# Four conditioned sequence layers on one core: side pieces of the scan loop at other units

### What does this kernel compute?

```python
def step(h, xs):                       # layers 0 and 1
    dA_t, dBu_t, C_t = xs
    h = dA_t * h + dBu_t
    y = jnp.einsum('ben,bn->be', h, C_t)
    return (h, y)
...
att = jnp.einsum('bnhl,bmhl->bnmh', q, k)           # layer 2
att = jax.nn.softmax(att + (1.0 - mask) * -1000000.0, axis=2)
y = jnp.einsum('bnmh,bmhl->bnhl', att, v)
...
att = jnp.einsum('bnhd,bnhl->bhdl', k, v)           # layer 3
y = jnp.einsum('bnhd,bhdl->bnhl', q, att)
```

### What does the change do?

Other numbers in `PLACES` for every stage except `l2_tail`, and single numbers in `SPECIAL`. The number of pieces, their order within a stage, the instructions of each and their waits are as before. In the diff, cut to its core, a line of "..." stands for further lines of the same kind.

```diff
 PLACES = {
     "l0_in": {
-        "PE": (12, 15, 23, 28, 29, 34, 36, 41, 42, 42),
-        "ACT": (5, 11, 15, 27, 31, 40, 42),
+        "PE": (13, 15, 23, 28, 29, 36, 36, 41, 42, 42),
+        "ACT": (0, 12, 15, 27, 31, 38, 42),
         "DVE": (-1, 8, 11),
-        "SP": (-9, 38),
+        "SP": (-6, 39),
...
     "prep0": {
-        "PE": (46, 47, 49, 53, 60, 69, 70, 74),
-        "ACT": (48, 52, 55, 56, 59, 64, 64, 64, 68, 69, 70, 74),
+        "PE": (46, 47, 53, 54, 60, 70, 71, 74),
+        "ACT": (52, 54, 55, 55, 57, 64, 64, 64, 68, 70, 71, 74),
...
     "l0_post": {
-        "PE": (43, 46, 75, 76, 80, 82, 83, 86),
-        "DVE": (46, 76, 85),
+        "PE": (43, 45, 75, 76, 80, 82, 83, 88),
+        "DVE": (45, 77, 85),
...
     "l1_post": {
-        "PE": (1, 2, 3, 4, 6, 6, 8, 9, 12),
-        "ACT": (8,),
-        "DVE": (2, 3, 11),
+        "PE": (0, 2, 5, 5, 6, 6, 7, 9, 12),
+        "ACT": (7,),
+        "DVE": (2, 5, 11),
...
     "l1_in": {
-        "DVE": (-2, 6, 6, 13, 14, 15, 16, 21, 23, 23, 25),
+        "DVE": (-1, 6, 13, 13, 14, 15, 16, 20, 22, 23, 24),
...
     "l2a": {
-        "DVE": (46, 48, 58, 60, 63, 64, 70, 72, 74, 84, 89, 91, 95, 97),
+        "DVE": (46, 48, 58, 60, 63, 64, 70, 72, 74, 83, 87, 93, 95, 97),
...
     "l2b": {
-        "PE": (4, 7, 12, 13, 15, 19, 21, 22, 22, 26, 32, 32, 34, 34, 36, 36, 38, 39, 39),
-        "ACT": (7, 14, 20, 23, 25, 26, 32, 35, 38, 39),
-        "DVE": (29, 40),
+        "PE": (4, 8, 13, 14, 15, 20, 21, 22, 22, 27, 32, 32, 34, 34, 36, 38, 40, 41, 42),
+        "ACT": (8, 15, 19, 23, 25, 26, 32, 35, 40, 41),
+        "DVE": (32, 42),
     },
     "l2_tail": {
         "PE": (43, 44, 44, 45),
         "ACT": (42, 44),
         "DVE": (42, 43, 46),
     },
     "l3": {
-        "DVE": (46, 49, 55, 57, 66, 73, 74, 76, 77, 83, 93),
-        "SP": (15, 61, 91, 318),
+        "DVE": (46, 50, 55, 57, 66, 73, 74, 76, 78, 81, 91),
+        "SP": (25, 64, 100, 321),
...
     "l3_tail": {
-        "PE": (85, 86, 87, 99),
+        "PE": (84, 86, 88, 97),
...
 SPECIAL = {     # turns -1, 1, 14, 15 and 16: one to four numbers each
...
         "l1_post": {
-            "PE": (1, 2, 4, 6, 6, 6, 7, 8, 11),
+            "PE": (2, 2, 4, 6, 6, 6, 7, 8, 11),
...
         "l2b": {
-            "PE": (3, 4, 11, 13, 13, 19, 19, 24, 24, 28, 30, 31, 34, 34, 35, 38, 39, 40, 42),
+            "PE": (4, 4, 11, 13, 13, 19, 19, 24, 24, 28, 30, 31, 34, 34, 35, 38, 39, 40, 42),
```

More of the change, by code:

```diff
@@ L100 @@
     "l0_in": {
-        "PE": (12, 15, 23, 28, 29, 34, 36, 41, 42, 42),
-        "ACT": (5, 11, 15, 27, 31, 40, 42),
+        "PE": (13, 15, 23, 28, 29, 36, 36, 41, 42, 42),
+        "ACT": (0, 12, 15, 27, 31, 38, 42),
         "DVE": (-1, 8, 11),
-        "SP": (-9, 38),
+        "SP": (-6, 39),
     },
     "prep0": {
-        "PE": (46, 47, 49, 53, 60, 69, 70, 74),
-        "ACT": (48, 52, 55, 56, 59, 64, 64, 64, 68, 69, 70, 74),
-        "DVE": (59, 66, 67),
-        "SP": (58, 303),
+        "PE": (46, 47, 53, 54, 60, 70, 71, 74),
@@ L111 @@
+        "ACT": (52, 54, 55, 55, 57, 64, 64, 64, 68, 70, 71, 74),
+        "DVE": (59, 65, 67),
+        "SP": (55, 295),
     },
     "prep1": {
[L113 to L116, removed]
+        "PE": (46, 48, 66, 69, 78, 92, 95, 96),
+        "ACT": (61, 67, 72, 72, 76, 79, 80, 80, 95, 95, 95, 96),
+        "DVE": (78, 82, 90),
+        "SP": (101, 130),
     },
     "l0_mx": {
-        "PE": (88, 90, 92, 93, 96),
@@ L120 @@
-        "ACT": (92, 94, 145),
+        "PE": (88, 90, 93, 94, 96),
+        "ACT": (94, 95, 139),
     },
     "l0_post": {
-        "PE": (43, 46, 75, 76, 80, 82, 83, 86),
-        "DVE": (46, 76, 85),
+        "PE": (43, 45, 75, 76, 80, 82, 83, 88),
+        "DVE": (45, 77, 85),
     },
     "l1_post": {
-        "PE": (1, 2, 3, 4, 6, 6, 8, 9, 12),
-        "ACT": (8,),
-        "DVE": (2, 3, 11),
-        "SP": (-15, 155),
+        "PE": (0, 2, 5, 5, 6, 6, 7, 9, 12),
+        "ACT": (7,),
+        "DVE": (2, 5, 11),
@@ L131 @@
+        "SP": (-10, 152),
     },
     "l1_in": {
-        "PE": (6, 8, 10, 10, 16, 17, 25, 27, 28, 28, 31),
-        "ACT": (2, 11, 12, 20, 29, 31),
-        "DVE": (-2, 6, 6, 13, 14, 15, 16, 21, 23, 23, 25),
+        "PE": (6, 7, 10, 10, 16, 18, 24, 26, 28, 28, 31),
+        "ACT": (4, 10, 13, 20, 29, 31),
+        "DVE": (-1, 6, 13, 13, 14, 15, 16, 20, 22, 23, 24),
     },
     "prep2": {
-        "PE": (31, 32, 33, 34, 37, 43, 44, 46),
-        "ACT": (32, 33, 35, 36, 36, 40, 40, 41, 44, 44, 44, 45),
@@ L140 @@
-        "DVE": (38, 42, 43),
-        "SP": (52, 125),
+        "PE": (31, 32, 33, 34, 39, 43, 44, 46),
+        "ACT": (32, 34, 36, 36, 39, 41, 41, 41, 44, 44, 44, 45),
+        "DVE": (40, 42, 43),
+        "SP": (51, 119),
     },
     "l2a": {
-        "PE": (49, 50, 51, 54, 55, 57, 59, 61, 63, 66, 70, 72, 76, 85, 89, 91, 95),
-        "ACT": (46, 49, 57, 61),
-        "DVE": (46, 48, 58, 60, 63, 64, 70, 72, 74, 84, 89, 91, 95, 97),
-        "SP": (-18, 64),
+        "PE": (48, 49, 50, 53, 56, 57, 59, 61, 63, 66, 70, 72, 75, 84, 91, 93, 95),
@@ L148 @@
+        "ACT": (46, 48, 55, 61),
+        "DVE": (46, 48, 58, 60, 63, 64, 70, 72, 74, 83, 87, 93, 95, 97),
+        "SP": (-20, 62),
     },
     "l2b": {
-        "PE": (4, 7, 12, 13, 15, 19, 21, 22, 22, 26, 32, 32, 34, 34, 36, 36, 38, 39, 39),
-        "ACT": (7, 14, 20, 23, 25, 26, 32, 35, 38, 39),
-        "DVE": (29, 40),
+        "PE": (4, 8, 13, 14, 15, 20, 21, 22, 22, 27, 32, 32, 34, 34, 36, 38, 40, 41, 42),
+        "ACT": (8, 15, 19, 23, 25, 26, 32, 35, 40, 41),
+        "DVE": (32, 42),
@@ L159 @@
     "l3": {
-        "PE": (53, 54, 54, 55, 55, 64, 66, 68, 71, 72, 74),
-        "ACT": (46, 53, 59, 62, 68, 70, 72, 79),
-        "DVE": (46, 49, 55, 57, 66, 73, 74, 76, 77, 83, 93),
-        "SP": (15, 61, 91, 318),
+        "PE": (52, 54, 54, 55, 55, 64, 66, 68, 71, 72, 74),
+        "ACT": (47, 53, 61, 63, 67, 70, 72, 79),
+        "DVE": (46, 50, 55, 57, 66, 73, 74, 76, 78, 81, 91),
+        "SP": (25, 64, 100, 321),
     },
     "l3_tail": {
-        "PE": (85, 86, 87, 99),
+        "PE": (84, 86, 88, 97),
         "ACT": (86,),
@@ L183 @@
             "DVE": (56, 64, 66),
-            "SP": (50, 299),
+            "SP": (50, 301),
         },
@@ L241 @@
             "DVE": (78, 83, 86),
-            "SP": (90, 106),
+            "SP": (92, 106),
         },
@@ L311 @@
             "DVE": (46, 49, 55, 61, 63, 65, 70, 72, 74, 81, 83, 88, 95, 97),
-            "SP": (-28, 67),
+            "SP": (-27, 67),
         },
         "l2b": {
-            "PE": (3, 4, 11, 13, 13, 19, 19, 24, 24, 28, 30, 31, 34, 34, 35, 38, 39, 40, 42),
+            "PE": (4, 4, 11, 13, 13, 19, 19, 24, 24, 28, 30, 31, 34, 34, 35, 38, 39, 40, 42),
             "ACT": (3, 14, 17, 23, 27, 27, 32, 36, 39, 40),
@@ L327 @@
             "DVE": (51, 54, 56, 60, 69, 69, 73, 75, 76, 82, 91),
-            "SP": (31, 47, 93, 289),
+            "SP": (35, 47, 93, 289),
         },
@@ L376 @@
             "DVE": (51, 54, 56, 60, 69, 69, 73, 75, 76, 82, 91),
-            "SP": (31, 45, 93, 289),
+            "SP": (35, 45, 93, 289),
         },
```

### Where does the old version spend its time?

One profiled execution on the slowest core, in us unless ns is written; L12 is line 12 of the kernel. 1 busy time (PEld: TensorE's weight loads), 2 busy tenths in 40 slices (PEclk: granted clock), 3 DMA queues, 4 the chain that ended last, 5 costly groups with the idle time before them and its releaser, 6 DMA issues.

```text
span 3438.0 us, 63772 instructions
## 1 busy us (share of the span) xinstructions
PE 3071.5 (89%) x21758; PEld 2542.2 (74%) x21758; DVE 2680.5 (78%) x3450; ACT 2874.9 (84%) x6603; POOL 2668.5 (78%) x3086
## 2 busy tenths in 40 slices
PE   7577788999999999999999999999999999897875
PEld 3466677878787888878787878888887878774643
DVE  0376798979798989889797989898897979792631
ACT  1577889899999999999999999999999899883622
POOL 0296999989898988989898989888898979890600
PEclk8798999999999999999999999999999999997966
DMA  4122222222222222222222322222222222220100
GB/s 166 44 71 64 74 82 72 85 64 84 66 84 67 82 70 70 84 63 87 64 85 62 87 66 83 70 73 79 66 87 64 81 64 73 64 73 14 44 0 8
DMA packets 132289, 239.67 MB, mean 70 GB/s; under 512 B 15198, under 2 KB 30878, under 8 KB 131567
## 3 DMA queue, kind: packets, MB, share of 16 engines
q1 hardware_dynamic: 131968, 235.59, 22.6%
HBM read 230.45 MB, written 5.08 MB: 69 GB/s over the span
## 4 chain that ended last, share of the span: by engine, by line
PE 56%; ACT 16%; DVE 11%; POOL 8%; issue 6%; DMA 0%; POOLq 0%; DVEq 0%; ACTq 0%; SPq 0%
PE ps_b L933 12%; PE ps_y L961 12%; PE ps_v L1137 6%; ACT decay L999 5%; POOL g L1053 5%; DVE hst L1038 5%; PE ps_x L1649 4%; PE ps_x L1143 3%; ACT dbut L1009 3%; PE ps_x L1624 3%; PE ps_x L1137 3%; POOL dbut L1018 2%; PE ps_v L1143 2%; PE ps_x L1659 2%; PE ps_v L1188 2%
## 5 line engine op out<-in xcount | busy, mean ns | idle before, releaser
L1053 POOL TENSOR_TENSOR g<-hst,c_bc 128x512 f32<-128x512 f32 x1536 | 1972.4, 1284 | 375.9 <-PE ps_y L961 281.9
L1038 DVE TENSOR_TENSOR_SCAN hst<-decay,ps_b 128x512 f32<-128x512 f32 x1536 | 1820.4, 1209 | 305.7 <-PE ps_b L933 143.0
L999 ACT ACTIVATE decay<-delta,acoef 128x256 f32<-128x256 f32 x3072 | 1379.6, 499 | 25.3 <-DVE hst L1038 24.6
L933 PE MATMUL ps_b<-ident,dbut 128*128 128x128 f32 x6144 | 937.2, 275 | 135.4 <-DVE hst L1038 57.0
L961 PE MATMUL ps_y<-ident,g 128*128 128x128 f32 x6144 | 937.1, 275 | 29.8 <-ACT u L1344 14.8
L1018 POOL TENSOR_SCALAR dbut<-dut,bcm 128x256 f32<-128x256 f32 x1536 | 769.0, 501 | 201.0 <-ACT dut L1245 201.0
L933 PEld LDWEIGHTS ps_b<-ident,dbut 128*128 128x128 f32 x6144 | 700.9, 141 | 212.7 <-issue 117.5
L961 PEld LDWEIGHTS ps_y<-ident,g 128*128 128x128 f32 x6144 | 728.0, 141 | 151.5 <-issue 42.8
L1009 ACT ACTIVATE dbut<-dut,bcm 128x256 f32<-128x256 f32 x1536 | 768.6, 501 | 17.8 <-PE ps_b L933 14.7
L1649 PE MATMUL ps_x<-qT,kT 32*128 32x256 f32 x1024 | 158.4, 430 | 20.9 <-ACT pT L1702 19.3
L1702 ACT ACTIVATE pT<-ps_x 128x1024 f32<-128x1024 f32 x128 | 129.3, 1010 | 51.4 <-PE ps_x L1659 49.2
(11 more groups left out here) (195 smaller groups left out, 3703.6 us busy)
## 6 DMA issues: line engine op xcount, KB each, us to landing
c_bc<-c_rows SPq DMA_DIRECT2D x768, 256.0 KB, 3.1
ada_w<-in_ada_w_dram SPq DMA_DIRECT2D x1, 5120.0 KB
weights<-in_weights_dram SPq DMA_DIRECT2D x1, 4320.0 KB, 34.1
x<-in_x_dram SPq DMA_DIRECT2D x16, 256.0 KB, 4.0
rows_bc<-mod_rows SPq DMA_DIRECT2D x16, 256.0 KB, 3.9
gate<-mod_rows SPq DMA_DIRECT2D x32, 128.0 KB, 4.0
out_dram<-x SPq DMA_DIRECT2D x16, 256.0 KB, 2.2
wc<-in_wc_dram SPq DMA_DIRECT2D x1, 2048.0 KB, 21.1
```

The lines of the kernel that those rows point to most:

```text
L933: last = nc.tensor.matmul(ps_b[:, u % 2, e * T + t * P:e * T + (t + 1) * P], dbut[:, u % NDBU, t, e * P:(e + 1) * P], ident[:, :], is_tran ...
L999: last = nc.scalar.activation(decay[:, u % (DA_AHEAD + 2), e, :], delta[s][:, eb, :], ACT.Exp, scale=acoef[:, s, eb, n:n + 1])
L1038: nc.vector.tensor_tensor_scan(line(hst[:, u % NHST, :, :].rearrange("p e t -> p (e t)")), line(decay[:, u % (DA_AHEAD + 2), :, :].rearran ...
L1053: nc.gpsimd.tensor_tensor(g[:, u % NG, :, :], hst[:, u % NHST, :, :], c_bc[:, k % NCB * CHUNK + n % CHUNK, :].unsqueeze(1) .broadcast_to([ ...
```

### How long did it take before?

| | |
|---|---|
| median of three runs | 3442.08 us |
| profiled execution, own time | 3439.72 us |
| profiled execution, span | 3438.0 us |
| mean granted TensorE clock | 0.96 |
| TensorE busy | 3071.5 us, 89% |
| ScalarE busy | 2874.9 us, 84% |
| VectorE busy | 2680.5 us, 78% |
| GpSimd busy | 2668.5 us, 78% |
| DMA traffic | 239.67 MB, mean 70 GB/s |
| chain that ended last | TensorE 56%, ScalarE 16%, VectorE 11%, GpSimd 8%, issue 6% |

### What happened to the run time?

The kernel needs nearly the same time, 0.25% less.

The kernel after takes 3432.29 us (median of 13 runs, 3427.52 to 3439.54), the kernel before in the same series 3442.63 us (13 runs). The ratio is 0.9975, 95% interval 0.9966 to 0.9984: 0.25% faster, 10.3 us by the medians. The forecast was 3427 us with a range of 3408 to 3450.

What follows compares the result with a forecast made beforehand. TensorE was taken as the limit in the middle stretch. Two removed waits, 2.4 us a turn, make 29 us in twelve turns; half kept, 15 us, gives 3442 - 15 = 3427 us, range 3408 to 3450 us.

Steps and rivals of the forecast that it cites:

- TensorE is the engine nearest its limit, and a side piece that waits holds the scan up: Middle stretch: TensorE busy 191.86 and 192.10 of 200 us, in program order; placement can win at most 4% there.
- The wait for the gated multiply, 13.2 us in nine turns, goes: TensorE at unit 46 waits for L1405, behind three other VectorE pieces; moving both to 45 removes 13.2 us in nine turns.
- The wait at the end of the attention, 8.6 us in nine turns, goes and is gained too: TensorE closes at 39 a piece VectorE runs at 40; putting both at 42 removes 8.6 us in nine turns.
- The prediction's own way to a slower end: Unit 42 pieces delay TensorE at 43, scan wait (L1038) absorbs gains: about 3458 us; slower by over 0.2%, chance 0.18.
- Half of 29 us is kept, 15 us: Both waits give 2.4 us a turn, 29 us in twelve; ScalarE at 94% is next, so half, 15 us, is kept.
- The new units of the attention's end might cost TensorE 2 us a turn at unit 43: Reciprocals, norm statistics and ScalarE's norm piece meet in unit 42; TensorE at 43 waits about 2 us a turn.
- VectorE's wait for the transposes, 0.8 us a turn, goes: VectorE's wait for TensorE's transposes, 0.8 us a turn, also goes; no gain counted because VectorE has slack.

### Why the kernel became 0.25% faster, and where the prediction held

The main cause is one pair of numbers. In the general table (`PLACES`, turns 2 to 13) the gated multiply of layer 0 on VectorE (L1405), and TensorE's wait for it, went from unit 46 of the turn to unit 45. The multiply itself takes 0.66 us, but at unit 46 it stood behind a residual addition and two pairs of norm statistics, which held VectorE from 1296.98 to 1299.80 us in one turn of the profile before; TensorE, in order and with the scan's transposes behind it, stood still for 1.47 us. That move alone, in the kernel before, gives a ratio of 0.9970 (0.9960 to 0.9981); that move alone undone, in the kernel after, gives 1.0001 (0.9990 to 1.0011) and takes the whole gain away. Both ways the steady turn (the time for one element, mean of nine turns in the middle) changes by 0.9 us: 188.6 to 187.7 us in the kernel before, 187.2 to 188.0 us in the kernel after.

**TensorE is the engine nearest its limit, and a side piece that waits holds the scan up.** Right, for this wait. TensorE's busy time in 200 us of the middle rose from about 192 to about 194 us.

**The wait for the gated multiply, 13.2 us in nine turns, goes.** Right; it is in no list of the kernel after. But 5.0 us of it stood there for another reason: the same matmul then waits 0.6 us a turn for ScalarE's copy L1245, which had been hidden behind the longer wait. 13.2 - 5.0 = 8.2 us in nine turns is 0.9 us a turn, the change of the turn that was measured.

**The wait at the end of the attention, 8.6 us in nine turns, goes and is gained too.** This is the step that failed: the wait went, and nothing was gained. With TensorE's closing wait moved alone, from unit 39 to 41, the kernel took 1.0011 of the time before (0.9999 to 1.0022) and nine turns took 1697.1 us against 1697.0. The wait for L1751 is gone there, and TensorE waits 26.7 us for the scan (L1038) where it had waited 17.9: 8.8 us more for 8.6 less. The scan it waits for stands on VectorE behind the attention's reciprocals (L1744), which wait for TensorE's transposes (L1668) as before; TensorE was only early there. With both waits moved together in the kernel before the turn is 187.7 us, as with the gated multiply moved alone. So two waits in one list, of one engine and of 13.2 and 8.6 us, were worth 0.9 us a turn and nothing. The prediction's own way to a slower end had the gains taken up by the wait for the scan; for this wait that is what happened. In the new placement it was not tried apart.

**Half of 29 us is kept, 15 us.** The size came out near (10.3 us by the medians), and that was in part luck. The half was not worked out from a wait; it was laid over both together, and ScalarE, at 94%, was named as the next limit. In fact one kept 0.9 of its 1.5 us and the other none of its 1.0 us. Twelve turns at 0.9 us are 11 us.

**The other moves were not priced.** They matter twice. In the steady turn they give 0.5 us more (188.04 us with the gated multiply at 46 and all else new, against 188.56 before); which of them do was not tried. Against that, the new units of turns 2 and 3 make one multiply of VectorE (L1263, in turn 2) take 4.97 us in place of 1.47, and the stretch from element 1 to 2 (layer 1's SiLU of the one to that of the other) goes from 176.2 to 182.0 us; from element 12 to 13 another 1.5 us are lost. The end is that all the moved numbers, 127 of them, together give what one pair gives alone: 0.9975 for all, 0.9970 for the pair, with overlapping intervals. With turns 2 and 3 at their former units the stretch is back at 176.2 us, but the ratio, 0.9971 (0.9962 to 0.9981), can't be told from that of the full change.

**The new units of the attention's end might cost TensorE 2 us a turn at unit 43.** They didn't: the wait there (L1130 for the normalized rows) is 3.0 us in nine turns, 0.3 us a turn. But the units of the stages hang together. With the attention's pieces and the gated multiply back at their former units, and all else new, the kernel took 1.0092 of the time before, because the change had put the multiply-add L1252 at the unit that the attention's piece had left; TensorE then waited 1.7 us a turn for it.

**VectorE's wait for the transposes, 0.8 us a turn, goes.** Wrong: it is 7.2 us in nine turns before and after. It was given no price, as VectorE has slack. But this is the wait that the scan stands behind at the attention's end, and with TensorE's own closing wait moved alone it is that scan that TensorE waits for. No run takes this wait away, so what it costs isn't shown.

### What carries over to other kernels?

In a list of waits of an in-order engine, ask of each what the engine waits for next: where it soon waits for the main loop anyway, taking the first wait away only lengthens the second. Where a short piece on another engine is waited for, look at the timeline for what stands ahead of it on that engine at the same place; moving it ahead of those, by one slot, gave here by itself as much as the whole change, and the rest of the change without it gave nothing (1.0001). When several placements are changed together, undo them one at a time in the final kernel as well as doing them alone in the first: a piece moved into a slot that another piece had left makes both orders matter.

### What did the runs show of the hardware?

VectorE's multiply of two SBUF tensors (L1263, 128x1024 float32) stands at three places in a steady turn. At one it takes 1.20 to 1.22 us, and then the GpSimd multiply L1053 beside it takes 1.7 to 2.2 us in place of 1.27; at the other two it takes 1.45 to 1.81 us in most turns. But it takes 4.97, 4.96 and 4.95 us once in each of the three kernels whose turn 2 has all or most of the new units. In the profile after it began at 629.43, while GpSimd's L1053 ran until 629.48; five more GpSimd instructions followed without a pause, 629.47 to 633.33 us, each at its usual length, and the multiply ended 1.07 us behind them. So it seems to have made hardly any progress until GpSimd ran out of work. In the kernel before GpSimd had its next instruction ready as well: there the multiply, begun at 622.32, ended 1.10 us after L1053 did (622.69), and GpSimd's next instruction took 1.45 us in place of 0.48. What differs in the traces is the moment of the start: 0.36 us ahead of the next GpSimd instruction there, 0.01 to 0.04 us ahead of it in the three long cases. That this is the cause was not tried.

The Trainium skill, page "SBUF — State Buffer", section "Who interferes with whom", says that a VectorE instruction with two SBUF inputs contends with a GpSimd instruction that reads SBUF, and its section "SBUF: two separate sides" that whichever starts first holds the shared ports for its whole instruction while the other is fully blocked. The trace of the kernel before agrees, with either engine held up by one instruction of the other; that of the kernel after shows VectorE blocked by a row of GpSimd's instructions and not by one.

Behind that stall TensorE ran nothing from 632 to 636 us. The granted clock was 0.62 from 636 to 638 us, 0.50 from 638 to 642 (1.2 GHz, the lower of its two levels), 0.68 from 642 to 644, and 1.00 again from 644; four transposes of the scan (L933) took 1.06 us at the lower level and 0.60 at the upper one. The kernel before has 1.00 throughout, with TensorE busy 4.00 us of 632 to 636.
